# Graph attention with a residual layer norm: a second unit of each tile turned by DMA, and the normalisation moved to VectorE

**Profile.** How to read it: one execution, slowest core, us unless ns; L and a number is a source line. 1 busy time by engine, 2 the same in 40 slices (tenths; PEclk the granted TensorE clock), 3 DMA queues, 4 the chain that set the end, 5 groups by cost and what they waited for, 6 DMA issues and landing times.

```text
span 478.2 us, 11572 instructions
## 1 busy us (share of the span) xinstructions
PE 454.0 (95%) x3777; PEld 343.9 (72%) x3777; DVE 440.5 (92%) x859; ACT 418.4 (87%) x559; POOL 429.4 (90%) x295
## 2 busy tenths in 40 slices
PE   6879999999999999999999999999999999999974
PEld 5347777777777777777777777777777777777763
DVE  5989999999999999999999999999999999999983
ACT  5888899998898889889888988988898898889891
POOL 1759799999999999999999999999999999999931
PEclk9999999999999999999999999999999999999999
DMA  7964516545434764744455454445545445770120
GB/s 246 413 241 158 195 53 205 204 183 199 155 127 154 205 204 181 199 147 134 158 204 204 182 198 145 135 158 204 204 183 199 143 134 160 205 193 17 23 57 16
DMA packets 46136, 80.43 MB, mean 168 GB/s; under 512 B 35584, under 2 KB 41728, under 8 KB 41728
## 3 DMA queue, kind: packets, MB, share of 16 engines
q1 hardware_dynamic: 45408, 79.70, 49.8%
q10 hardware_dynamic: 672, 0.00, 0.1%
HBM read 69.21 MB, written 2.10 MB: 149 GB/s over the span
## 4 chain that ended last, share of the span: by engine, by line
PE 43%; DVE 25%; issue 20%; POOL 5%; DMA 3%; ACT 2%; SPq 1%; DVEq 1%; POOLq 0%
PE work_ps L535 11%; PE work_ps L555 10%; DVE probT_lo L878 10%; DVE probs L929 8%; PE score_ps L489 6%; PE work_ps L557 5%; PE score_ps L498 5%; PE score_ps L490 5%; DVE probs L942 4%; DMA adj<-in_adj 3%; POOL probs L394 3%; POOL mask L388 2%; ACT probT_hi L769 2%; DVE chunk_max L929 1%; DVE stats L991 1%
## 5 line engine op out<-in xcount | busy, mean ns | idle before, releaser
L394 POOL TENSOR_TENSOR probs<-probs,relu 128x1024 f32<-128x1024 f32 x93 | 220.3, 2369 | 9.1 <-ACT relu L706 8.9
L388 POOL TENSOR_SCALAR mask<-adj 128x1024 bf16<-128x1024 int32 x128 | 172.2, 1356 | 12.6 <-DMA adj<-in_adj 12.6
L555 PE MATMUL work_ps<-xparts,probT_hi 128*128 128x257 f16 x896 | 174.5, 274 | 3.0 <-DVE probT_lo L878 2.3
L769 ACT ACTIVATE probT_hi<-work_ps 128x512 f16<-128x512 f32 x224 | 132.8, 593 | 42.1 <-PE work_ps L535 41.4
L878 DVE SCALAR_TENSOR_TENSOR probT_lo<-work_ps,probT_hi 128x512 f16<-128x512 f32 x224 | 153.0, 683 | 11.5 <-ACT probT_hi L769 11.1
L557 PE MATMUL work_ps<-xparts,probT_lo 128*128 128x129 f16 x896 | 162.5, 218 | 0.0
L706 ACT ACTIVATE relu<-probs,relu_bias 128x1024 f32<-128x1024 f32 x124 | 142.1, 1146 | 0.3 <-DVE chunk_max L929 0.3
L535 PEld LDWEIGHTS work_ps<-ident,probs 128*128 128x128 f32 x896 | 110.9, 140 | 41.2
L535 PE MATMUL work_ps<-ident,probs 128*128 128x128 f32 x896 | 134.1, 273 | 0.0
L739 ACT ACTIVATE probs<-probs,shift 128x1024 f32<-128x1024 f32 (+1 forms) x128 | 132.8, 1038 | 0.0
L929 DVE CUSTOM_DVE_ANT_0 probs<-score_ps,mask,chunk_max 128x1024 f32<-128x1024 f32 x93 | 118.0, 1269 | 0.0
(11 more groups left out here) (75 smaller groups left out, 312.9 us busy)
## 6 DMA issues: line engine op xcount, KB each, us to landing
adj<-in_adj SPq DMA_DIRECT2D x30, 2048.0 KB, 7.3
adj<-in_adj SPq DMA_DIRECT2D x4, 1024.0 KB, 12.6
x<-in_x SPq DMA_DIRECT2D x4, 512.0 KB, 8.6
out<-normed SPq DMA_DIRECT2D x32, 64.0 KB, 1.6
turned<-turn SPq DMA_TRANSPOSE x32, 2.7
w_col<-in_L_gnn_W ACTq DMA_DIRECT2D x1, 2.0 KB, 4.6
b_all<-in_L_gnn_b ACTq DMA_DIRECT2D x1, 2.0 KB, 6.7
```

The costliest lines, as they stand in the source:

```text
L388: nc.gpsimd.tensor_scalar(in_blocks(mask[:, s, cols]), in_rows(adj[:, s, cols]), -1.0, BIG, ALU.add, ALU.mult).then_inc(mask_ready, 1)
L394: nc.gpsimd.tensor_tensor(part, part, relu[:, c % 2, :], ALU.add).then_inc(leaky_ready, 1)
L555: nc.tensor.matmul(mixed_ps[:, 0:2 * D + 1], hi, xparts[:, m, 0:2 * D + 1], start=begin, stop=False, skip_group_check=True)
L769: nc.scalar.activation(out, trans_ps[:, bank(i, g), :], ACT.Copy, scale=PROB_SCALE).then_inc(high_ready, 1)
```

**Timings so far.**

| | before |
|---|---|
| median of 3 runs (lowest to highest) | 480.27 us (480.21 to 480.36) |
| profiled execution, its own time | 480.12 us |
| its span in the trace | 478.2 us |
| granted TensorE clock, share of full | 0.998 |
| PE busy | 454.0 us, 95% |
| DVE busy | 440.5 us, 92% |
| ACT busy | 418.4 us, 87% |
| POOL busy | 429.4 us, 90% |
| DMA, mean over the span | 168 GB/s |
| chain that ended last | PE 43%, DVE 25%, issue 20%, POOL 5%, DMA 3%, ACT 2% |

**Task.**

```python
def _L0_gnn_ref(hidden, adj, W, b):
    hw = hidden[None, :, :] * W[:, None, :]
    e = jnp.einsum('knd,md->knm', hw, hidden) + b[:, None, None]
    e = jax.nn.leaky_relu(e, negative_slope=0.2)
    alpha = jnp.where(adj == 1, e[0], -9000000000000000.0)
    alpha = jnp.where(adj == 2, e[1], alpha)
    alpha = jnp.where(adj == 3, e[2], alpha)
    alpha = jnp.where(adj == 4, e[3], alpha)
    alpha = jax.nn.softmax(alpha, axis=-1)
    return alpha @ hidden

x = _layernorm(x + _L0_gnn_ref(x, adj, W, b), axis=-1)   # eps 1e-5
```

**Patch.**

- `TURNED` goes from 1 to 2: units 0 and 1 of each tile are turned by the DMA, and units 2 to 7 transposed by TensorE.
- The turned units are mixed one behind unit 6 and one behind unit 7; in the last tile they go behind units 5 and 6, and unit 7 ends the accumulation.
- The normalisation (`normed = (y - mean) * rstd`) goes from GpSimd to VectorE, 22 slots behind the first mix of its tile (20 in the last tile but one). GpSimd keeps rstd.
- In VectorE's order bn_stats goes from lag 9 to 10, var_eps from 10 to 11, and bn_aggr behind the maximum of its slot, so that y, bn_stats, the leaky sum and the normalisation stand in four different odd slots. The store's lag goes from 5 to 6 tiles.

```diff
@@ -41,7 +41,7 @@
 FLAG_SCORE = 1e15
 FLAG_PART = 32768.0
 UNITS = 8
-TURNED = 1
+TURNED = 2
 UNITS_T = UNITS - TURNED
 EXPS = UNITS_T // 2 + TURNED % 2
 
@@ -251,7 +251,12 @@
 
             k = UNITS_T * i + g - TURNED - 4
             if k >= 0:
-                eng.wait_ge(mixed, UNITS * (k // UNITS_T) + k % UNITS_T + 1)
+                t = k % UNITS_T
+                eng.wait_ge(mixed, UNITS * (k // UNITS_T) + t + (2 if t == UNITS_T - 1 else 1))
+
+        def is_last(tile):
+
+            return isinstance(tile, int) and tile == TILES - 1
 
         def exists(tile):
 
@@ -300,6 +305,7 @@
         HI_LAG = T_LAG
         LO_LAG = T_LAG + 1
         MIX_LAG = T_LAG + 2
+        NORM_LAG = MIX_LAG + 22
 
 
 
@@ -320,7 +326,7 @@
             sp.dma_start(adj[:, 1, 0:N // 2], adj_rows[1, :, 0, 0:N // 2]).then_inc(adj_begun[1], 16)
             sp.dma_start(adj[:, 1, N // 2:N], adj_rows[1, :, 0, N // 2:N]).then_inc(adj_loaded[1], 16)
 
-            STORE_LAG = 5
+            STORE_LAG = 6
             TURN_LAG = 3
 
             def pair(j):
@@ -331,7 +337,7 @@
                         sp.dma_start(adj[:, s, :], adj_rows[s, :, bass.ds(j, 1), :]).then_inc(adj_loaded[s], 16)
                     k = i - STORE_LAG
                     if exists(k):
-                        store(k, j - 3 + s, 1 - s)
+                        store(k, j - 3, s)
                     if exists(i - TURN_LAG):
                         turn_tile(i - TURN_LAG, 1 - s)
 
@@ -393,16 +399,10 @@
                 pool.wait_ge(relu_ready, QUARTERS * i + c + 1)
                 nc.gpsimd.tensor_tensor(part, part, relu[:, c % 2, :], ALU.add).then_inc(leaky_ready, 1)
 
-            def normalise(i, s):
+            def deviation(i, s):
                 pool.wait_ge(eps_added, i + 1)
                 nc.gpsimd.tensor_tensor(rstd[:, s:s + 1], var_eps[:, s:s + 1], minus_half[:, :],
                                         ALU.pow).then_inc(rstd_ready, 1)
-                pool.wait_ge(rstd_ready, i + 1)
-                if not first(i, 2):
-                    pool.wait_ge(stored[s], 8 * (i - s))
-                settled(pool)
-                nc.gpsimd.tensor_scalar(normed[:, s, :], y[:, s, :], mean_var[:, s, 0:1], rstd[:, s:s + 1],
-                                        ALU.subtract, ALU.mult).then_inc(norm_ready, 1)
 
             for c in range(QUARTERS):
                 make_mask(0, 0, c)
@@ -414,7 +414,7 @@
                         if exists(i) and not first(i, HEAD) and c < QUARTERS - 1:
                             leaky(i, s, c)
                         if c == 1 and exists(i - 3):
-                            normalise(i - 3, 1 - s)
+                            deviation(i - 3, 1 - s)
                         if exists(i + 1):
                             make_mask(i + 1, 1 - s, c)
 
@@ -426,7 +426,7 @@
                 pair(j)
 
 
-            normalise(TILES - 1, 1)
+            deviation(TILES - 1, 1)
             pool.wait_ge(flag_ready, 1)
             general = pool.value_load(flag_word[0:1, 0:1], min_val=0, max_val=1)
             with pool.If(general > 0):
@@ -543,12 +543,9 @@
                     if g == TURNED and not first(i):
                         pe.wait_ge(y_ready, i)
                     mix_unit(i, g)
-                    if g == UNITS - 1:
-                        mix_turned(i, off % 2, 0)
-                for n in range(1, TURNED):
-                    off, u = back_t(j, r, MIX_LAG + UNITS + n - 1)
-                    if u == 0 and exists(2 * j + off):
-                        mix_turned(2 * j + off, off % 2, n)
+                    n = g - (UNITS - 3 if is_last(i) else UNITS - 2)
+                    if 0 <= n < TURNED:
+                        mix_turned(i, off % 2, n)
 
             def mix_block(m, hi, lo, begin, end):
 
@@ -566,7 +563,8 @@
                 n = probT_slot(i, g)
                 for k in range(BLOCKS):
                     last = mix_block(g * BLOCKS + k, probT_hi[:, n, P * k:P * k + P], probT_lo[:, n, P * k:P * k + P],
-                                     g == TURNED and k == 0, False)
+                                     g == TURNED and k == 0,
+                                     is_last(i) and g == UNITS - 1 and k == BLOCKS - 1)
                 last.then_inc(mixed, 1)
 
             def mix_turned(i, s, g):
@@ -575,7 +573,7 @@
                 for k in range(BLOCKS):
                     m = g * BLOCKS + k
                     last = mix_block(m, turned[:, s, m, :], turned[:, s, TURNED * BLOCKS + m, :],
-                                     False, m == TURNED * BLOCKS - 1)
+                                     False, not is_last(i) and m == TURNED * BLOCKS - 1)
                 last.then_inc(mixed, 1)
 
             def pair(j):
@@ -732,7 +730,7 @@
             def exp_chunk(i, s, c):
 
                 cols = slice(max(HALF * c, TURNED * BANK), HALF * c + HALF)
-                if cols.start == cols.stop:
+                if cols.start >= cols.stop:
                     return
                 wait_leaky(i, c)
                 part = probs[:, s, cols]
@@ -965,7 +963,7 @@
 
             def do_tail(j, r, step):
 
-                off, u = back_0(j, r, MIX_LAG + (8, 8, 8, 9, 10, 10)[step])
+                off, u = back_0(j, r, MIX_LAG + (8, 8, 8, 10, 10, 11)[step])
                 i = 2 * j + off
                 if u or not exists(i):
                     return
@@ -998,6 +996,19 @@
                     nc.vector.tensor_scalar(var_eps[:, s:s + 1], mean_var[:, s, 1:2], EPS, None,
                                             ALU.add).then_inc(eps_added, 1)
 
+            def do_norm(j, r):
+
+                for i, slot in ((TILES - 2, -2), (2 * j + back(r, NORM_LAG)[0], 0)):
+                    off, u = back(r, NORM_LAG + slot)
+                    if u or 2 * j + off != i or not exists(i) or (slot == 0 and i == TILES - 2):
+                        continue
+                    s = i % 2
+                    dve.wait_ge(rstd_ready, i + 1)
+                    if not first(i, 2):
+                        dve.wait_ge(stored[s], 8 * (i - s))
+                    nc.vector.tensor_scalar(normed[:, s, :], y[:, s, :], mean_var[:, s, 0:1], rstd[:, s:s + 1],
+                                            ALU.subtract, ALU.mult).then_inc(norm_ready, 1)
+
             def do_range_flags(step):
 
                 n = QUARTERS
@@ -1051,10 +1062,11 @@
                     do_tail(j, r, 1)
                     do_tail(j, r, 2)
                     do_tail(j, r, 3)
-                    do_tail(j, r, 4)
+                    do_norm(j, r)
                     do_masked(j, r)
                     do_tail(j, r, 5)
                     do_max(j, r, 1)
+                    do_tail(j, r, 4)
                     do_last_leaky(j, r)
                     if isinstance(j, int) and j == 0 and r in (4, 6):
                         split_xT(r // 2)
```

**Effect.** New time over old: 0.975, so faster.

The changed kernel takes 468.18 us (467.85 to 468.31, 4 runs) against 480.24 us of the kernel before in the same comparison: a ratio of 0.975, 95% interval 0.9733 to 0.9767. That is 12 us less, where 470.5 us had been forecast, with 465.5 to 477 us as the range.

A forecast was written before the change was run, and what follows sets the result against it. GpSimd was taken to fill the 13.95 us tile, and VectorE to bound it afterwards at 13.6 us with waits. Saving 0.35 us over about 28 tiles, some 10 us, gives 480.3 - 10 = about 470.5 us, range 465.5 to 477.

The forecast's parts named there:

- GpSimd set the tile before: Steady stretch: GpSimd fills the 13.95 us tile, busy 195.54 of 200 us, the other 4.46 us its own wait.
- GpSimd's relief of 1.1 us, to 12.85 us a tile: GpSimd's steady tile: loses the 0.80 us normalisation and the 0.3 us wait ahead of it, 13.95 to 12.85 us.
- The largest engine left is VectorE, 13.5 us a tile, 13.6 with waits: Steady tile after: VectorE largest of four at 13.5 us, plus 0.1 us of waits between it and TensorE.
- The term for the normalisation: On VectorE, normalising a 128x128 tile was assumed to cost about what bn_stats does, 0.28 us.
- The 13.24 us of VectorE's busy time before: VectorE's busy share of a steady tile before, 189.81 / 14.33, rising to about 13.5 us with the normalisation.
- TensorE loses 0.44 us a tile and comes to 13.35 us: TensorE drops one unit's four transposes, 0.44 us; its busy share falls from 13.79 to about 13.35 us a tile.
- ScalarE's crowded slots and the doubled transposing DMA: Slower side, chance 0.08: ScalarE overruns a slot, delaying copies for VectorE; with the DMA, tile grows 0.15 us, about 484 us.
- The drain gains under 1 us: At the kernel's end, the shorter normalisation saves under 1 us.

**Why the prediction was right.**

**GpSimd set the tile before: right, and the main cause.** The prediction read a tile (128 rows) of 13.95 us as GpSimd's: 195.54 us busy of 200, and the other 4.46 us its own wait between rstd and the normalisation. The time fell mainly because GpSimd was relieved: with the normalisation alone moved to VectorE the kernel took 471.36 us against 480.59: 9.2 of the 12 us, at 13.62 us a tile. With the second turned unit alone it took 481.26 us, GpSimd still at 195.54 us of 200.

**GpSimd's relief of 1.1 us, to 12.85 us a tile: too small.** GpSimd is busy for 181.03 us of 200 after, 12.2 us a tile. The prediction counted the normalisation and the wait ahead of it. It missed that one of GpSimd's four masks had been held up by VectorE's leaky sum in every tile, 2.10 us instead of 1.13; after the change none is. It made no difference to the forecast, since other engines set the tile from there on.

**The largest engine left is VectorE, 13.5 us a tile, 13.6 with waits: right, but from a sum that was wrong in two terms, and in part by luck.** The measured tile is 13.51 us, and VectorE is busy for 198.51 of 200 us, 13.41 us a tile. The term for the normalisation was mis-sized: 0.28 us had been taken from bn_stats, which reads the same tile, and it measured 1.08. Alone it takes 0.35 us; the rest is waiting for GpSimd's mask, behind which it ends by 0.08 us in tile after tile. The row of bn_stats couldn't tell this, since bn_stats isn't held up so: with the normalisation alone moved it began 0.28 us into a mask and took 0.28 to 0.29 us. What made up for most of it is a gain that the prediction had not seen: VectorE's leaky sum of a quarter fell from 2.08 to 1.45 us in the mean, because it no longer stands wholly between two masks. The rest, some 0.27 us a tile, is that VectorE's records overlap more, 1.91 us a tile instead of 1.64, now that it hardly waits between them. The 13.24 us of VectorE's busy time before held some 0.9 us of waiting inside the leaky sum. A busy share that holds waiting isn't a floor.

The Trainium skill, "SBUF — State Buffer", section "Who interferes with whom", says that VectorE and GpSimd share one pair of ports, that a VectorE operation like `tensor_scalar` can enter a mode that takes it, that one with two SBUF inputs contends with a GpSimd operation that reads SBUF, and that whoever issues first gets the pair for the whole instruction while the other "fully blocks". The trace agrees, in the 0.08 us above and in the leaky sum and the two masks of the kernel before: two masks of 1.13 us were booked with 3.18 us, 0.9 us more than their own length, while the sum stood between them. That it is the ports that the two wait for, no run here shows.

**TensorE loses 0.44 us a tile and comes to 13.35 us: about right, and worth little here.** With one unit turned and the normalisation on VectorE, TensorE fills 200.00 of 200 us at 13.62 us a tile; with two units turned and only one column normalised (462.05 us) it is at 199.96 and 13.28 us. That is 0.34 us between them, and in the second of these kernels weight loads still wait for VectorE for 6.2 us of the 200. But in the kernel as changed VectorE is the later engine: 471.36 us with the normalisation alone, 470.55 us with the second unit added, 468.18 us with the new slots of the tail as well. The second unit gave about 0.8 us, within the noise of the comparison, while the tail's short operations stood in their old places (slots) in VectorE's order; with it the normalisation began inside a mask, 1.08 us instead of 0.47, and VectorE went from 192.46 to 198.46 us of 200. The new slots, which the prediction gave no term, are worth about 2 us; what they would give with one turned unit wasn't run.

**ScalarE's crowded slots and the doubled transposing DMA: the way to the slower side, and it didn't come.** VectorE's wait for ScalarE's copies fell from 4.5 us in 200 to none. The transposing DMA went from 2.7 to 3.7 us to landing, and between 200 and 400 us no wait of TensorE for it is booked. With the second turned unit alone both waits were there, 14.2 us in 200 for the copies of the turned units and 0.9 us of TensorE's weight loads for the DMA, and the kernel took 481.26 us against 480.59; but GpSimd, full in that kernel, waited for neither.

**The drain gains under 1 us: nothing.** From the last full tile's bn_aggr to the end it is 22.7 us before and 22.9 us after, though the last normalisation fell from 0.80 to 0.35 us.

**What to carry to other kernels.**

Find the engine that waits for nobody: here GpSimd's few idle microseconds were all its own, and relieving TensorE, busier by the count, gave nothing (481.26 us against 480.59), while relieving GpSimd alone gave 9.2 us. The chain followed back from the last instruction didn't name it: it gave GpSimd 5% of the span before, and 50% after, when GpSimd had 19 us of slack in 200. When work goes from GpSimd to VectorE, price it by the GpSimd operation that will run beside it, not by its own length: 0.35 us alone became 1.08 beside a mask and 0.47 beside the end of another operation. And look in VectorE's long operations for such waits before taking their busy time as a floor, since a change of timing gives them back or moves them elsewhere.

**What the runs showed of the hardware that wasn't expected.**

- A 128x128 f32 normalisation on VectorE took 0.35 us with GpSimd idle, 0.47 us where it met the end of GpSimd's leaky sum, and 1.08 us where it began just behind a mask. In all tiles of the steady stretch of these kernels it ended 0.08 to 0.09 us behind the GpSimd operation that ran when it began.
- The same operation on one column took 0.258 us inside a running mask, and didn't wait for it (in the drain it took 0.26 to 0.27); that is hardly less than 0.35 for 128 columns, while var_eps, also one column, took 0.15.
- A transposing DMA of twice the columns took 3.7 us to landing instead of 2.7 in the median, while the packets under 512 B of the whole execution went from 35584 to 68352. Size isn't all: with the normalisation alone moved, one unit took 4.1 us in the median, up to 6.3 us while a load of `adj` was under way, and 2.7 us again in the last three tiles, where none was.
